# Vision tower kernel: tokens return to their order by products with the sorted rows stationary, then transposes; statistics by groups of tiles

## Chip, cores and metric

The kernel runs on one core of one Trainium2 chip, as a single launch. The metric is device time in microseconds (us). An execution's time is somewhat longer than its span in the trace, which runs from the first to the last recorded instruction.

## What is computed

1,152 tokens (32 images of 36 patches) of 128 values go through two layers. In the first layer's feed-forward part every token is sent to one of 64 experts, in the second layer's to one of 8. Around the change the computation is this, for each of the two expert stages:

```python
order = stable_argsort(expert_of_token)
sorted_rows = x[order]
y_sorted = expert(sorted_rows)
y = y_sorted[inverse(order)]
h = y * scale_of_token + residual
h = (h - mean(h)) / sqrt(var(h) + 1e-5)
```

The first stage's `h` goes into the second layer's attention (8 heads of causal, kernel-feature attention in blocks of 32 tokens). The second stage's `h` is the kernel's output.

## The kernel before

The tokens are nine tiles of 128 (`NT` = 9). PE, DVE, ACT, POOL and SP each have a program written out by hand, and they wait for each other by counting semaphores. An engine's order is the order in which its code is written.

Both expert stages sort the tokens by expert with products by 0/1 matrices, run the experts over windows of the sorted columns, and collect the results in the columns of `B[5]`. `columns_to_rows` (L676) transposes these nine tiles into PSUM, and ACT's `rows_out` (L1170) copies them to `yrows`: slots on the partitions, 128 values beside each other. DVE's `make_unperm` (L1749) makes nine 0/1 matrices `unperm[s]`, one for each tile of slots: row = slot, column = token.

The way back is `unsort(r, i)` (L633; `r` = 0 in the first stage, 1 in the second). For tile `i` of tokens, PE adds up nine products, each with 128 columns of `unperm[s]` as the stationary operand and `yrows[:, s]` as the moving one:

```python
for s_ in range(NT):
    last = nc.tensor.matmul(ps[:, o:o + 128], unperm[s_][:, i * 128:(i + 1) * 128], yrows[:, s_, :],
                            start=(s_ == 0), stop=(s_ == NT - 1))
```

The result has tokens on the partitions. Three PSUM banks take turns. DVE's `unsort_and_norm` (L1767) follows tile by tile: combine with the residual (`scalar_tensor_tensor`, L1772), `bn_stats`, `bn_aggr` and the addition of eps (`tile_stats`, L1757), then POOL's power -0.5 (L1419), and the scaling (`tile_norm`, L1763) of the tile before, so that POOL's step lies beside DVE's next tile.

In the first stage (r = 0) PE does tiles 0 to 4, then `tokens_T(0)` (three transposes of finished tiles, which ACT copies to `xT`), tile 5, and then the first units of the next layer between the last tiles. A unit is `project_features(g, h, side)` (L758): two products of 384 columns into two PSUM banks. ACT takes both signs of its first half (`relu_parts`, L1211), and DVE multiplies them with the second half (`product`, L1840, two instructions). Two pairs of banks take turns, so unit n waits until DVE is done with unit n - 2. `between` (L1856) has DVE do the first three units' products between its last tiles; then comes a memset of `gk4` (L1968), and the loop over the other units. `gram` (L768) and the `beta` products (L932) follow for each head and once.

In the second stage (r = 1) PE's way back comes after the shared expert's products (`shared_down`, L985), and is PE's last work. DVE's last scaling lets SP store the output (L369).

Of the kernel before, what the change touches and what calls it, by code (L numbers as in the profile page):

```python
# [31 lines left out]
NT = 9  # L32
N = NT * 128
# [33 lines left out]
def vit_kernel(nc, A, out, stop=99, dbg=None):  # L67
    with ExitStack() as ctx:
# [116 lines left out]
        def sems(*names):  # L185
            for n in names:
# [6 lines left out]
        sems("parts_high", "parts_rest", "parts_mid", "parts_low", "oh_ready", "rank_ps", "cnt_ready", "start_ps", "route_cols", "rows_ps", "pair_cols", "late_ps", "slots_ready", "pairs_ps", "pairs_ready",  # L193
             "perm_made", "perm_used", "unperm_made", "unsort_ps", "unsort_used", "tile_var", "tile_rstd", "hb_ready", "twice_ready", "sorted_ready", "win_ps", "upper_ps", "win_copied", "upper_copied", "upper_ready", "merged", "u_ready", "cell_ready", "first_cells", "ov0_ready", "yT_ps",
             "accs_copied", "hn_ready", "posrow_ready", "late_slots", "late_row_ps", "upper_made", "frac_ready")
# [67 lines left out]
        for g in range(3):  # L263
            if g:
                UNITS += [("sum", g - 1, 1)]
            for h in range(NH):
# [3 lines left out]
                if h == 4:  # L270
# [10 lines left out]
                 (6, 0), (7, 0), (6, 1), (8, 0), (7, 1), (8, 1)]  # L281
        NORM = {bk: NT + n + 1 for n, bk in enumerate(NORMS)}
        ACT_HALVES = {3: (0, 1), 4: (0, 1), 5: (0, 1), 6: (1,), 7: (1,), 8: (1,)}

        SHARED = [(i, *cg) for i, cg in enumerate([(c, g) for c in range(4) for g in range(2)] + [(c, 2) for c in range(4)])]

        UNSORT_BANK = [2, 5]
        XT_BANK = [7, 4, 3]

# [22 lines left out]
        def _(sp):  # L312
# [25 lines left out]
            if stop > 3:  # L338
                for dst, n in ((sw1, "sw1"), (sw2, "sw2")):
                    load(dst, A[n], "in_ffn")  # L340
                sp.wait_ge(S["win_copied"], (HG + LG) * GRP)
                sp.wait_ge(S["upper_copied"], HG * GRP)
                sp.wait_ge(S["ov0_ready"], 1)
                load(w_heads, A["qkw"], "in_heads")

                sp.wait_ge(S["unsort_ps"], NT)
# [26 lines left out]
        def _(pe):  # L373
# [258 lines left out]

            def unsort(r, i):  # L633

                n = r * NT + i
                if i >= 3:
                    pe.wait_ge(S["unsort_used"], n - 2)
                o = (UNSORT_BANK[r] + i % 3) * 512
                for s_ in range(NT):
                    if i == 0:  # L640
                        pe.wait_ge(S["unperm_made"], r * NT + s_ + 1)
                    last = nc.tensor.matmul(ps[:, o:o + 128], unperm[s_][:, i * 128:(i + 1) * 128], yrows[:, s_, :],  # L642
                                            start=(s_ == 0), stop=(s_ == NT - 1))
                post(last, "unsort_ps")

            def expert_windows(w, late, p):
# [78 lines left out]
            pe.wait_ge(S["accs_copied"], 1)  # L725
            for i in range(4):
                unsort(0, i)
            if stop == 3:
                for i in range(4, NT):
                    unsort(0, i)  # L730
                return
# [10 lines left out]

            unsort(0, 4)
            tokens_T(0)
            unsort(0, 5)

# [169 lines left out]
            for g in range(3):  # L916
                for h in range(NH):
# [3 lines left out]
                    if g and h == 0:  # L921
                        gram(g - 1, NH - 1)
                    if g == 0 and h < 2:
                        unsort(0, 6 + 2 * h)
                    if g == 0 and h == 1:
# [12 lines left out]
                    if g and h == 0:  # L938
                        values(g - 1, 0)
                        values(g - 1, 1)  # L940
                    if g == 0 and h == 0:
                        unsort(0, 7)
                    if h:
# [105 lines left out]
            pe.wait_ge(S["accs_copied"], 2)  # L1049
            for i in range(NT):  # L1050
                unsort(1, i)

        @block.scalar
        def _(act):
# [101 lines left out]
            def copy_windows(p):  # L1156
# [3 lines left out]
                for g in range(HG + LG):  # L1160
# [7 lines left out]
                    at = following  # L1168

            def rows_out(r):  # L1170
                act.wait_ge(S["yT_ps"], r + 1)
                post(nc.scalar.activation(B[4][:, 0:N], ps[:, 1536:1536 + N], ACT.Copy), "accs_copied")
# [33 lines left out]
            for c in (slice(0, 2), slice(HD, HD + 1)):  # L1206
                nc.scalar.activation(w_heads[:, :, c], w_heads[:, :, c], ACT.Copy, scale=-1.0).then_inc(S["edges_ready"], 1)
            if stop == 3:
                return
# [163 lines left out]
            act.wait_ge(S["top_ready"], 1)  # L1373
            post(nc.scalar.activation(wtop[:], wtop[:], ACT.Exp), "wtop_exp")

        @block.gpsimd
        def _(pool):
# [39 lines left out]
            def tile_inv_sqrt(n, i):  # L1417
                pool.wait_ge(S["tile_var"], n)
                post(nc.gpsimd.tensor_tensor(rstd[:, i:i + 1], rstd[:, i:i + 1], mhalf[:, 0:1], ALU.pow), "tile_rstd")  # L1419

            def unsort(n0):
                for i in range(NT):
                    tile_inv_sqrt(n0 + i + 1, i)

            pool.wait_ge(S["accs_copied"], 1)
            for s_, sign in ((0, 1.0), (1, -1.0)):
                nc.gpsimd.memset(featT[:, :, s_, :, 32], sign).then_inc(S["signs_set"], 1)
            unsort(0)
            for b, k in NORMS:
# [4 lines left out]
            if stop > 4:  # L1434
                pool.wait_ge(S["sh_early_done"], 2)
                pool.wait_ge(S["perm_used"], 2 * NT)
                post(nc.gpsimd.tensor_tensor(HB[:, 0:6, :], HB[:, 0:6, :], sh_early.rearrange("p (t d) -> p t d", d=128), ALU.add),
                     "sh_added")
                unsort(3 * NT)

        @block.vector
        def _(dve):
# [323 lines left out]

            def unsort_and_norm(r, n0, name, between=lambda i: None):  # L1767

                for i in range(NT):
                    dve.wait_ge(S["unsort_ps"], r * NT + i + 1)  # L1770
                    o = (UNSORT_BANK[r] + i % 3) * 512
                    done(dve, nc.vector.scalar_tensor_tensor(HA[:, i, :], ps[:, o:o + 128], scl[:, i:i + 1], HB[:, i, :],  # L1772
                                                             ALU.mult, ALU.add), "unsort_used")
                    tile_stats(HA, i)
                    if i:
                        post(tile_norm(HA, i - 1, n0 + i), name)
                    between(i)
                post(tile_norm(HA, NT - 1, n0 + NT), name)

# [75 lines left out]

            def between(i):  # L1856
                if i >= 6:
                    product(0, (i - 6) // 2, i % 2, 0)
                    product(0, (i - 6) // 2, i % 2, 1)

# [219 lines left out]
            dve.wait_ge(S["sh_added"], 1)  # L2080
            unsort_and_norm(1, 3 * NT, "y_final")

# [105 lines left out]
```

## Time and profile before

| what | value |
| --- | --- |
| median of 3 runs | 556.23 us (555.02 to 557.11) |
| profiled execution, its own time | 555.2 us |
| its span | 553.4 us |
| PE matmul busy | 468.7 us, 85% |
| DVE busy | 398.1 us, 72% |
| ACT busy | 210.1 us, 38% |
| POOL busy | 57.8 us, 10% |
| mean granted TensorE clock | 0.967 |

Busy times are of one engine; engines overlap, and the shares don't add up to a whole. The path that sets the end goes from engine to engine: by the page's chain it is 44% PE, 36% DVE, 8% issue, 5% ACT. A matmul's recorded duration includes its passage through the array, so neighbouring matmuls overlap in the records, and their spacing is what they take of a stream. A product in f32 leaves two matmul records and two weight-load records (PEld), a transpose in f32 one of each.

### The profile page before, as it was taken

What the parts mean: (1) busy time and instruction counts of PE and PEld (TensorE: products, weight loads), DVE (VectorE), ACT (ScalarE), POOL (GpSimd) and SP (SyncE); (2) the same over time, 40 slices, a digit from 0 to 9 for tenths busy, and PEclk for the clock granted to TensorE, in tenths of its full rate; (3) what the DMA queues carried; (4) which work ended last, traced back from release to release, by engine and by line L of the source; (5) the groups of instructions that cost most, each with busy time, mean ns of one, the idle gap of its engine ahead of it and who ended that gap; (6) DMA issues with size and microseconds to landing.
All of it is one profiled execution on the core that took longest, in us unless ns stands there. A gap on an engine that the chain in (4) does not pass through costs nothing.

```text
span 553.4 us, 12175 instructions
## 1 busy us (share of the span) xinstructions
PE 468.7 (85%) x4843; PEld 318.0 (57%) x4851; DVE 398.1 (72%) x1017; ACT 210.1 (38%) x439; POOL 57.8 (10%) x88
## 2 busy tenths in 40 slices
PE   6989777789979889899996889788636799999996
PEld 3555443347922239697543444455435667699995
DVE  0469997798859996555558998999999748224474
ACT  1126812345594425314543343334123452334420
POOL 0010022104006000120000000011000330100012
PEclk9999999989989999999999899999787999999998
DMA  7999000000030000004000000000000440000001
GB/s 246 431 414 197 4 1 2 0 1 2 2 115 1 0 2 1 1 2 153 1 2 0 3 1 1 3 3 2 1 3 1 156 153 1 1 1 0 3 1 43
DMA packets 5783, 27.07 MB, mean 49 GB/s; under 512 B 864, under 2 KB 3552, under 8 KB 4832
## 3 DMA queue, kind: packets, MB, share of 16 engines
q1 hardware_dynamic: 5728, 26.30, 13.5%
q8 instruction: 39, 0.64, 0.5%
q14 instruction: 16, 0.13, 0.1%
HBM read 25.71 MB, written 0.59 MB: 48 GB/s over the span
## 4 chain that ended last, share of the span: by engine, by line
PE 44%; DVE 36%; issue 8%; ACT 5%; DMA 2%; POOL 1%; SPq 1%; DVEq 1%; ACTq 0%; POOLq 0%
PE ps L642 6%; PE ps L1022 5%; PE ps L627 5%; DVE regA L1849 5%; DVE lower L1926 5%; DVE k L1924 4%; PE ps L765 4%; PE ps L667 4%; PE ps L766 3%; PE ps L1034 2%; DVE regA L1829 2%; DMA regA<-in_patches 2%; DVE HA L1461 2%; PE ps L987 2%; PE ps L899 2%
## 5 line engine op out<-in xcount | busy, mean ns | idle before, releaser
L1849 DVE SCALAR_TENSOR_TENSOR regA<-ps,regW 128x384 f32<-128x384 f32 x96 | 49.0, 553 | 15.6 <-ACT regW L1216 14.8
L765 PE MATMUL ps<-regW 128*128 128x384 f32 x96 | 43.0, 530 | 15.5 <-DVE regA L1849 13.1
L1216 ACT ACTIVATE regW<-ps 128x384 f32<-128x384 f32 x48 | 23.6, 491 | 72.9 <-PE ps L766 72.9
L1829 DVE COPY_PREDICATED regA<-ball,ps 128x768 f32<-128x768 int32 x45 | 40.6, 1039 | 4.5 <-ACT ball L1195 4.5
L766 PE MATMUL ps<-regW 128*128 128x384 f32 x96 | 39.2, 491 | 0.0
L2071 DVE TENSOR_TENSOR regA<-ps,regA 128x512 f32<-128x512 f32 x16 | 11.1, 691 | 34.2 <-ACT regA L1346 34.2
L1419 POOL TENSOR_TENSOR rstd<-rstd,mhalf 128x1 f32<-128x1 f32 x36 | 20.6, 571 | 118.3 <-DVE rstd L1761 94.4
L707 PE MATMUL ps<-ohs,regA 128*128 128x384 bf16 x96 | 25.8, 353 | 7.6 <-DVE regA L1829 1.2
L1926 DVE TENSOR_TENSOR lower<-lower,k 128x30 f32<-128x30 f32 (+14 forms) x90 | 29.8, 331 | 3.1
L765 PEld LDWEIGHTS ps<-regW 128*128 128x128 f32 x96 | 15.0, 191 | 29.5 <-DVE regA L1849 21.7
L667 PE MATMUL ps<-ball,regW 128*128 x256 | 30.8, 279 | 1.1 <-DVE ball L1834 0.6
L1164 ACT ACTIVATE ball<-ps 128x128 f32 x80 | 22.2, 277 | 24.6 <-PE ps L667 16.0
L1022 PE MATMUL ps<-ball,regW 128*128 x256 | 31.1, 275 | 0.5 <-issue 0.5
L1924 DVE TENSOR_TENSOR k<-lower 128x30 f32<-128x30 f32 (+14 forms) x90 | 30.0, 333 | 2.0
L667 PEld LDWEIGHTS ps<-ball,regW 128*128 128x128 f32 x256 | 29.5, 191 | 2.7 <-issue 2.6
L1022 PEld LDWEIGHTS ps<-ball,regW 128*128 128x128 f32 x256 | 29.8, 192 | 1.1 <-issue 1.1
L627 PE MATMUL ps<-ball 128*128 128x384 bf16 x162 | 27.5, 326 | 0.0
L401 PE MATMUL ps<-zb,oneb 128*128 128x512 bf16 x116 | 27.3, 379 | 0.2
L782 PEld LDWEIGHTS ps<-regA 128*32 128x32 f32 x1152 | 17.9, 112 | 15.3 <-issue 11.9
L766 PEld LDWEIGHTS ps<-regW 128*128 128x128 f32 x96 | 18.4, 191 | 12.9 <-issue 0.3
L1195 ACT ACTIVATE ball<-ball,cst 128x1152 int32<-128x1152 f32 x15 | 18.8, 1255 | 17.0 <-DVE regA L1829 16.9
L1795 DVE COPY regA<-ps 128x128 f32 x64 | 18.6, 291 | 9.2 <-DVE regA L1795 1.8
(312 smaller groups left out, 937.2 us busy)
## 6 DMA issues: line engine op xcount, KB each, us to landing
regW<-in_w SPq DMA_DIRECT2D x3, 2048.0 KB, 7.8
regW<-in_wd SPq DMA_DIRECT2D x1, 4096.0 KB, 18.8
regW<-in_wu SPq DMA_DIRECT2D x1, 4096.0 KB, 28.7
regA<-in_tab SPq DMA_DIRECT2D x2, 1024.0 KB, 18.4
regW<-in_qkw SPq DMA_DIRECT2D x1, 1544.0 KB, 6.5
regA<-in_patches SPq DMA_DIRECT2D x1, 1296.0 KB, 10.8
regA<-in_patches SPq DMA_DIRECT2D x1, 972.0 KB, 12.2
cst<-in_consts SPq DMA_DIRECT2D x1, 878.0 KB, 9.3
```

What stands on the lines that cost most here:

```text
L401: nc.tensor.matmul(ps[:, o:o + 512], oneb[:], zb[:], start=True, stop=True)
L627: last = nc.tensor.matmul(ps[:, 1536 + g * 512:1536 + g * 512 + 384], parts[i][:, t * 128:(t + 1) * 128], perms[t % 4][:, g * 384:(g + 1) ...
L642: last = nc.tensor.matmul(ps[:, o:o + 128], unperm[s_][:, i * 128:(i + 1) * 128], yrows[:, s_, :], start=(s_ == 0), stop=(s_ == NT - 1))
L667: last = nc.tensor.matmul(ps[:, o:o + 128], wt, B[4][:, bass.ds(at[i], 128)], start=True, stop=True)
L707: nc.tensor.matmul(ps[:, o:o + 384], tab_hi[:, w:w + 128], ohs[:, cols_], start=True, stop=False)
L765: nc.tensor.matmul(unit_at(n, 0, 384), w[:, HD + 1:TURNS], x, start=True, stop=True)
L766: post(nc.tensor.matmul(unit_at(n, 1, 384), w[:, 0:2 * HD], x, start=True, stop=True), "unit_ps")
L1022: last = nc.tensor.matmul(ps[:, o:o + 128], wt, B[4][:, bass.ds(starts[k % 4], 128)], start=True, stop=True)
L1829: post(nc.vector.copy_predicated(dst, m.unsqueeze(1).to_broadcast([128, 2, 384]), src), "tab_used")
L1849: ins = nc.vector.scalar_tensor_tensor(featT[:, r % 6, low, :, 0 if side else 33:32 if side else 65], unit_at(n, 1, 384).rearrange("p (c t ...
L1924: own(nc.vector.tensor_tensor(t, lower3[:, 0:j, j:j + 1].to_broadcast([128, j, n]), lower3[:, j:j + 1, j + 1:32].to_broadcast([128, j, n]) ...
L1926: own(nc.vector.tensor_tensor(rest_, rest_, t, ALU.add))
```

## The change

The operands of the way back change places. `yrows[:, s]` is stationary, and several tiles' columns of `unperm[s]` move past it in one product: three groups of three tiles for r = 0, groups of four, three and two tiles for r = 1 (`UNSORT`). The result has the 128 values on the partitions. ACT copies each group from PSUM to `unsorted` (in `B[3]`), PE transposes it tile by tile into another bank (`unsort_rows`), and only then DVE has its rows. The transposes of a group are issued after the third product of the next one, those of the last group at the end. All products of r = 0 now come before `tokens_T(0)` and the first unit. DVE does combine, statistics, aggregate and eps for a group before the next step, POOL takes the power for a group at once, and the scalings come right behind it; of the units' products only the first lies in `between`. ACT has three copies more in each stage, written before `tokens_T(0)` for r = 0 and as its last work for r = 1. SP's load of w1 waits for three groups where it waited for nine tiles. The semaphore counts follow.

```diff
--- before.py
+++ after.py
         UNSORT_BANK = [2, 5]
+        UNSORT = [[(0, 3), (3, 6), (6, 9)], [(0, 4), (4, 7), (7, 9)]]
+        unsorted = B[3][:, 0:N].rearrange("p (t n) -> p t n", n=128)
+
+        def unsort_place(r, k, rows):
+
+            return (UNSORT_BANK[r] + ((2, 1, 0)[k] if rows else k % 2)) * 512
+
...
-            def unsort(r, i):
-
-                n = r * NT + i
-                if i >= 3:
-                    pe.wait_ge(S["unsort_used"], n - 2)
-                o = (UNSORT_BANK[r] + i % 3) * 512
+            def unsort(r, k):
+
+                a, b = UNSORT[r][k]
+                o = unsort_place(r, k, False)
+                if k == 2:
+                    pe.wait_ge(S["unsort_cols"], 3 * r + 1)
                 for s_ in range(NT):
-                    if i == 0:
+                    if k == 0:
                         pe.wait_ge(S["unperm_made"], r * NT + s_ + 1)
-                    last = nc.tensor.matmul(ps[:, o:o + 128], unperm[s_][:, i * 128:(i + 1) * 128], yrows[:, s_, :],
+                    if k and s_ == 3:
+                        unsort_rows(r, k - 1)
+                    last = nc.tensor.matmul(ps[:, o:o + (b - a) * 128], yrows[:, s_, :], unperm[s_][:, a * 128:b * 128],
                                             start=(s_ == 0), stop=(s_ == NT - 1))
                 post(last, "unsort_ps")
+
+            def unsort_rows(r, k):
+
+                a, b = UNSORT[r][k]
+                pe.wait_ge(S["unsort_cols"], 3 * r + k + 1)
+                o = unsort_place(r, k, True)
+                for t in range(a, b):
+                    last = nc.tensor.transpose(ps[:, o + (t - a) * 128:o + (t - a + 1) * 128], unsorted[:, t, :], I)
+                post(last, "unsort_rows")
 
             def expert_windows(w, late, p):
 
@@ -723,11 +741,10 @@
...
             columns_to_rows(0)
             spare_products(5)
             pe.wait_ge(S["accs_copied"], 1)
-            for i in range(4):
-                unsort(0, i)
+            for k in range(3):
+                unsort(0, k)
+            unsort_rows(0, 2)
             if stop == 3:
-                for i in range(4, NT):
...
-            unsort(0, 4)
             tokens_T(0)
-            unsort(0, 5)
...
-                    if g == 0 and h < 2:
-                        unsort(0, 6 + 2 * h)
...
-                    if g == 0 and h == 0:
-                        unsort(0, 7)
...
             pe.wait_ge(S["accs_copied"], 2)
-            for i in range(NT):
-                unsort(1, i)
+            for k in range(3):
+                unsort(1, k)
+            unsort_rows(1, 2)
...
+            def unsorted_columns(r, k):
+                a, b = UNSORT[r][k]
+                act.wait_ge(S["unsort_ps"], 3 * r + k + 1)
+                o = unsort_place(r, k, False)
+                post(nc.scalar.activation(unsorted[:, a:b, :], ps[:, o:o + (b - a) * 128].rearrange("p (t n) -> p t n", n=128), ACT.Copy),
+                     "unsort_cols")
...
-            def unsort(n0):
-                for i in range(NT):
-                    tile_inv_sqrt(n0 + i + 1, i)
+            def unsort(r, n0):
+                for k, (a, b) in enumerate(UNSORT[r]):
+                    pool.wait_ge(S["tile_var"], n0 + k + 1)
+                    post(nc.gpsimd.tensor_tensor(rstd[:, a:b], rstd[:, a:b], mhalf[:, a:b], ALU.pow), "tile_rstd")
...
-            def unsort_and_norm(r, n0, name, between=lambda i: None):
-
-                for i in range(NT):
-                    dve.wait_ge(S["unsort_ps"], r * NT + i + 1)
-                    o = (UNSORT_BANK[r] + i % 3) * 512
-                    done(dve, nc.vector.scalar_tensor_tensor(HA[:, i, :], ps[:, o:o + 128], scl[:, i:i + 1], HB[:, i, :],
-                                                             ALU.mult, ALU.add), "unsort_used")
-                    tile_stats(HA, i)
-                    if i:
-                        post(tile_norm(HA, i - 1, n0 + i), name)
-                    between(i)
-                post(tile_norm(HA, NT - 1, n0 + NT), name)
+            def unsort_and_norm(r, n0, name, between=lambda k: None):
+
+                for k, (a, b) in enumerate(UNSORT[r]):
+                    dve.wait_ge(S["unsort_rows"], 3 * r + k + 1)
+                    o = unsort_place(r, k, True)
+                    for i in range(a, b):
+                        post(nc.vector.scalar_tensor_tensor(HA[:, i, :], ps[:, o + (i - a) * 128:o + (i - a + 1) * 128], scl[:, i:i + 1],
+                                                            HB[:, i, :], ALU.mult, ALU.add), "unsort_used")
+                    for i in range(a, b):
+                        dve.wait_ge(S["unsort_used"], r * NT + i + 1)
+                        last = nc.vector.bn_stats(stats[:, i, :], HA[:, i, :])
+                    step(last)
+                    for i in range(a, b):
+                        last = nc.vector.bn_aggr(mv[:, i, :], stats[:, i, :])
+                    step(last)
+                    post(nc.vector.tensor_scalar(rstd[:, a:b], mv[:, a:b, 1], EPS, None, ALU.add), "tile_var")
+                    between(k)
+                    for i in range(a, b):
+                        post(tile_norm(HA, i, n0 + k + 1), name)
 
             route(E0, 0, 2, 128)
...
-            def between(i):
-                if i >= 6:
-                    product(0, (i - 6) // 2, i % 2, 0)
-                    product(0, (i - 6) // 2, i % 2, 1)
+            def between(k):
+                if k == 2:
+                    product(0, 0, 0, 0)
...
-                    if g == 0 and i < 3:
+                    if g == 0 and i < 1:
```

PE at the first reordering, from behind the fourth tile on, before (`ps<-ball,regW` and the like in L642 are the reordering's products, L740 is `tokens_T`, L765 and L766 are a unit):

```order
L642 MATMUL ps<-ball 128x128 x4
L740 MATMUL ps<-cst,HA 128x128 [waits h2_ready]
L740 MATMUL ps<-cst,HA 128x128 x2
L642 MATMUL ps<-ball,regW 128x128 [waits unsort_used]
L642 MATMUL ps<-ball,regW 128x128 x3
L642 MATMUL ps<-ball,fifth 128x128
L642 MATMUL ps<-ball 128x128 x4
L765 MATMUL ps<-regW 128x384 [waits xT_done,edges_ready,in_qkv]
L766 MATMUL ps<-regW 128x384
L642 MATMUL ps<-ball,regW 128x128 [waits unsort_used]
L642 MATMUL ps<-ball,regW 128x128 x3
L642 MATMUL ps<-ball,fifth 128x128
```

and now, from the third group's middle on (L651 are the products, L661 the new transposes, L757 is `tokens_T`, L780 and L781 are a unit):

```order
L651 MATMUL ps<-fifth,ball 128x384
L651 MATMUL ps<-ball 128x384 x4
L661 MATMUL ps<-cst,ball 128x128 [waits unsort_cols]
L661 MATMUL ps<-cst,ball 128x128 x2
L757 MATMUL ps<-cst,HA 128x128 [waits h2_ready]
L757 MATMUL ps<-cst,HA 128x128 x2
L780 MATMUL ps<-regW 128x384 [waits xT_done,edges_ready,in_qkv]
L781 MATMUL ps<-regW 128x384
L780 MATMUL ps<-regW 128x384
L781 MATMUL ps<-regW 128x384
L780 MATMUL ps<-regW 128x384 [waits unit_used]
L781 MATMUL ps<-regW 128x384
```

The products no longer alternate with units and `tokens_T`; a wait for ACT's copy (`unsort_cols`) stands before the last transposes, and `tokens_T(0)` and the first unit's wait for `xT_done` follow each other.

DVE at the end of the first reordering, before (L1849 is a unit's product):

```order
L1849 SCALAR_TENSOR_TENSOR regA<-ps,regW 128x12x32 [waits relu_done] x2
L1772 SCALAR_TENSOR_TENSOR HA<-ps,scl,HB 128x128 [waits unsort_ps]
L1759 BN_STATS stats<-HA 128x6 [waits unsort_used]
L1760 BN_AGGR mv<-stats 128x2 [waits dve_step]
L1761 TENSOR_SCALAR rstd<-mv 128x1 [waits dve_step]
L1765 TENSOR_SCALAR HA<-HA,mv,rstd 128x128 [waits tile_rstd]
L1849 SCALAR_TENSOR_TENSOR regA<-ps,regW 128x12x32 [waits relu_done] x2
L1765 TENSOR_SCALAR HA<-HA,mv,rstd 128x128 [waits tile_rstd]
L1968 MEMSET gk 128x1024
L1849 SCALAR_TENSOR_TENSOR regA<-ps,regW 128x12x32 [waits relu_done,l1_step]
```

and now (L1797 is the combine, L1789 the scaling, L1880 a unit's product):

```order
L1797 SCALAR_TENSOR_TENSOR HA<-ps,scl,HB 128x128 [waits unsort_rows]
L1797 SCALAR_TENSOR_TENSOR HA<-ps,scl,HB 128x128 x2
L1801 BN_STATS stats<-HA 128x6 [waits unsort_used] x3
L1804 BN_AGGR mv<-stats 128x2 [waits dve_step]
L1804 BN_AGGR mv<-stats 128x2 x2
L1806 TENSOR_SCALAR rstd<-mv 128x3 [waits dve_step]
L1880 SCALAR_TENSOR_TENSOR regA<-ps,regW 128x12x32 [waits relu_done] x2
L1789 TENSOR_SCALAR HA<-HA,mv,rstd 128x128 [waits tile_rstd] x3
L1999 MEMSET gk 128x1024
L1880 SCALAR_TENSOR_TENSOR regA<-ps,regW 128x12x32 [waits relu_done,l1_step]
```

Three pairs of unit products lay between the last tiles; one does now, and the memset stands between the first and the second unit's.

DVE at the end of the program, now:

```order
L1804 BN_AGGR mv<-stats 128x2 [waits dve_step]
L1804 BN_AGGR mv<-stats 128x2 x2
L1806 TENSOR_SCALAR rstd<-mv 128x3 [waits dve_step]
L1789 TENSOR_SCALAR HA<-HA,mv,rstd 128x128 [waits tile_rstd] x3
L1797 SCALAR_TENSOR_TENSOR HA<-ps,scl,HB 128x128 [waits unsort_rows]
L1797 SCALAR_TENSOR_TENSOR HA<-ps,scl,HB 128x128
L1801 BN_STATS stats<-HA 128x6 [waits unsort_used] x2
L1804 BN_AGGR mv<-stats 128x2 [waits dve_step]
L1804 BN_AGGR mv<-stats 128x2
L1806 TENSOR_SCALAR rstd<-mv 128x2 [waits dve_step]
L1789 TENSOR_SCALAR HA<-HA,mv,rstd 128x128 [waits tile_rstd] x2
```

The scaling of the middle group stands ahead of the last group's combine, and the last group's steps come in twos.

## Rows read from the trace of the kernel before

**Rows 1.** The page, busy time, share of the span and instructions

```profile
PE 468.7 (85%) x4843; PEld 318.0 (57%) x4851; DVE 398.1 (72%) x1017; ACT 210.1 (38%) x439; POOL 57.8 (10%) x88
```

**Rows 2.** Chain of waits at the end: start us, us, engine, written tile, line

```profile
529.91 16.09 PE ps L642 x144
```

**Rows 3.** Chain of waits at the first reordering

```profile
229.32 10.31 PE ps L642 x90
239.63 0.33 PE ps L740 x3
...
252.41 0.52 PE ps L740 x3
...
254.22 0.82 PE ps L782 x48
...
255.51 0.65 PE ps L765 x2
```

**Rows 4.** Timeline of the end: start us, us, engine, line, operation, written<-read, count

```profile
529.75 1.06 PE L642 MATMUL ps<-ball,regW 128*128 128x128 f32 x8
...
548.04 0.35 DVE L1772 SCALAR_TENSOR_TENSOR HA<-ps,scl,HB 128x128 f32<-128x128 f32 x1 [0.67 <-PE ps L642]
...
548.97 0.15 DVE L1761 TENSOR_SCALAR rstd<-mv 128x1 f32<-128x1 f32 x1
...
549.21 0.58 POOL L1419 TENSOR_TENSOR rstd<-rstd,mhalf 128x1 f32<-128x1 f32 x1 [1.43 <-DVE rstd L1761]
549.83 0.35 DVE L1765 TENSOR_SCALAR HA<-HA,mv,rstd 128x128 f32<-128x128 f32 x1 [0.44 <-POOL rstd L1419]
550.20 0.35 SPq L369 DMA_DIRECT2D out<-HA  x1
```

**Rows 5.** Chain of waits behind the first reordering

```profile
256.81 1.91 PE ps L749 x18
...
287.04 1.73 PE ps L807 x4
```

**Rows 6.** The page, costliest groups: busy us, mean ns, idle before

```profile
L1164 ACT ACTIVATE ball<-ps 128x128 f32 x80 | 22.2, 277 | 24.6 <-PE ps L667 16.0
```

**Rows 7.** Timeline of the first reordering, ACT behind tokens_T

```profile
240.00 0.49 ACT L1258 ACTIVATE regW<-ps 128x384 f32<-128x384 f32 x1 [9.44 <-PE ps L740]
```

**Rows 8.** Timeline of DVE, an earlier normalization of four tiles

```profile
96.82 1.11 DVE L1461 TENSOR_SCALAR HA<-HB,mv,rstd 128x128 f32<-128x128 f32 x4 [0.61 <-POOL rstd L1386]
97.85 0.86 DVE L1449 BATCH_NORM_STATS2 stats<-HB 128x6 f32<-128x128 f32 x4
98.75 0.38 DVE L1452 BATCH_NORM_AGGREGATE mv<-stats 128x2 f32<-128x6 f32 x4
```

**Rows 9.** Groups of POOL by form: busy us, mean ns, idle before

```profile
L1419 POOL TENSOR_TENSOR rstd<-rstd,mhalf 128x1 f32<-128x1 f32 x36 | 20.6, 571 | 118.3 <-DVE rstd L1761 94.4 <-DVE rstd L1956 23.8
...
L1386 POOL TENSOR_TENSOR rstd<-rstd,mhalf 108x3 f32<-108x3 f32 x3 | 2.5, 848 | 12.7 <-DVE rstd L1454 12.7
```

**Rows 10.** Timeline behind the first reordering, a memset and a unit

```profile
254.60 0.91 DVE L1968 MEMSET gk<- 128x1024 f32 x1 [0.16 <-issue]
...
255.35 0.81 PE L765 MATMUL ps<-regW 128*128 128x384 f32 x2
...
257.37 1.02 DVE L1849 SCALAR_TENSOR_TENSOR regA<-ps,regW 128x384 f32<-128x384 f32 x2 [0.80 <-ACT regW L1216]
```

**Rows 11.** Windows of PE: stretch, length, busy, granted clock, DMA share, GB/s

```profile
256.00:288.00 32.00, 31.47 (x450) 1.00 0.09 35
300.00:304.00 4.00, 1.82 (x5) 1.00 0.00 0
304.00:308.00 4.00, 4.00 (x54) 0.59 0.02 4
348.00:356.00 8.00, 4.75 (x120) 1.00 0.01 2
```

**Rows 12.** Line 642, its instructions: shortest, median and longest, ns

```profile
L642 PEld LDWEIGHTS ps<-ball,regW x144: 186/192/192, 229.3 to 546.5; 128*128 128x128 f32 x144
```

More of the change, by code:

```diff
@@ L193, in vit_kernel @@
         sems("parts_high", "parts_rest", "parts_mid", "parts_low", "oh_ready", "rank_ps", "cnt_ready", "start_ps", "route_cols", "rows_ps", "pair_cols", "late_ps", "slots_ready", "pairs_ps", "pairs_ready",
-             "perm_made", "perm_used", "unperm_made", "unsort_ps", "unsort_used", "tile_var", "tile_rstd", "hb_ready", "twice_ready", "sorted_ready", "win_ps", "upper_ps", "win_copied", "upper_copied", "upper_ready", "merged", "u_ready", "cell_ready", "first_cells", "ov0_ready", "yT_ps",
+             "perm_made", "perm_used", "unperm_made", "unsort_ps", "unsort_cols", "unsort_rows", "unsort_used", "tile_var", "tile_rstd", "hb_ready", "twice_ready", "sorted_ready", "win_ps", "upper_ps", "win_copied", "upper_copied", "upper_ready", "merged", "u_ready", "cell_ready", "first_cells", "ov0_ready", "yT_ps",
              "accs_copied", "hn_ready", "posrow_ready", "late_slots", "late_row_ps", "upper_made", "frac_ready")
@@ L281, in vit_kernel @@
                  (6, 0), (7, 0), (6, 1), (8, 0), (7, 1), (8, 1)]
-        NORM = {bk: NT + n + 1 for n, bk in enumerate(NORMS)}
+        NORM = {bk: 3 + n + 1 for n, bk in enumerate(NORMS)}
         ACT_HALVES = {3: (0, 1), 4: (0, 1), 5: (0, 1), 6: (1,), 7: (1,), 8: (1,)}
@@ L344, in _ @@
                 load(w_heads, A["qkw"], "in_heads")
-                sp.wait_ge(S["unsort_ps"], NT)
+                sp.wait_ge(S["unsort_ps"], 3)
                 load(w1, A["w1"], "in_ffn2")
@@ L725, in _ @@
             pe.wait_ge(S["accs_copied"], 1)
-            for i in range(4):
-                unsort(0, i)
+            for k in range(3):
+                unsort(0, k)
+            unsort_rows(0, 2)
             if stop == 3:
-                for i in range(4, NT):
-                    unsort(0, i)
                 return
@@ L1207, in _ @@
                 nc.scalar.activation(w_heads[:, :, c], w_heads[:, :, c], ACT.Copy, scale=-1.0).then_inc(S["edges_ready"], 1)
+            for k in range(3):
+                unsorted_columns(0, k)
             if stop == 3:
@@ L1374, in _ @@
             post(nc.scalar.activation(wtop[:], wtop[:], ACT.Exp), "wtop_exp")
+            for k in range(3):
+                unsorted_columns(1, k)
         @block.gpsimd
@@ L1427, in _ @@
                 nc.gpsimd.memset(featT[:, :, s_, :, 32], sign).then_inc(S["signs_set"], 1)
-            unsort(0)
+            unsort(0, 0)
             for b, k in NORMS:
@@ L1438, in _ @@
                      "sh_added")
-                unsort(3 * NT)
+                unsort(1, 3 + 2 * NT)
         @block.vector
@@ L1854, in product @@
                     post(ins, "unit_used")
-            def between(i):
-                if i >= 6:
-                    product(0, (i - 6) // 2, i % 2, 0)
-                    product(0, (i - 6) // 2, i % 2, 1)
+            def between(k):
+                if k == 2:
+                    product(0, 0, 0, 0)
+                    product(0, 0, 0, 1)
             dve.wait_ge(S["twice_ready"], 1)
@@ L2080, in _ @@
             dve.wait_ge(S["sh_added"], 1)
-            unsort_and_norm(1, 3 * NT, "y_final")
+            unsort_and_norm(1, 3 + 2 * NT, "y_final")
 def pack(a):
```

## The prediction

> **What bounds the kernel now.** I read the page first: PE is busy 85% of the span [rows 1], which alone says nothing about the two places that change. So I read the chain of waits there. At the end of the program the chain is PE alone for 16 us [rows 2], and then the last tile's steps one after the other. At the first reordering it is PE again [rows 3]: 90 records in one row, then four times 18 more among other PE work. Both reorderings lie wholly on the path. A product of 128 by 128 in f32 leaves two records, so each reordering is 162 records (9 tiles x 9 products x 2); the chain gives 144 in 16.09 us, 0.112 us each, 18.1 us per reordering. [Rows 4] show what follows the last product. The stream starts at 529.75 and 18.1 us later is 547.85; DVE's last combine starts at 548.04, so the handover costs 0.2, and 2.14 us of single steps lead to the last scaled tile at 550.18 and the store at 550.20.
>
> **The product stream.** The new products move 384 columns (at the end 512, 384 and 256) past one loaded `yrows` tile. Two records with 384 columns take 0.65 us [rows 3], four with 512 take 1.73 us [rows 5]: 0.325 and 0.4325 each. Against 0.112 for 128 columns that is 2.9 and 3.9 times the time for 3 and 4 times the columns. Time goes by columns, and the columns stay the same. First reordering: 54 x 0.325 = 17.55 us, 0.55 less than 18.1. Second: 18 x 0.4325 + 18 x 0.325 + 18 x 0.218 (half of 512, an estimate; the bounds are 0.217 and two short ones, 0.224) = 17.6, 0.5 less.
> The trace shows too why the short ones weren't dear: the 18 records with only 8 columns take 1.91 us, 0.106 each [rows 5], so a weight load's price is there anyway and 128 columns just fill it. A rule speaks for the change. The Trainium skill, "TensorE: Matmul & The Clock Gate", section "Back-to-back issue gap", gives some 81 ns sustained for 128 columns and 131 for 512, four times the columns for 1.6 times the time. By it, as an estimate, a reordering would shrink from 18.1 to about 8.5 us and the kernel would get over 10 us faster; [rows 3, 5] disagree for f32, and the sum goes by them.
>
> **The transposes** are new on PE: nine per reordering. Three take 0.33 us in a row [rows 3], so 1.0 us. Net, PE's work per reordering grows by about 0.45 us.
>
> **The end of the program.** PE starts the stream as before (shared products run until then). Products and the seven transposes that lie between them take 17.6 + 0.77 = 18.35 us against 18.1, so the last product comes 0.25 us later. Then, in place of one DVE wait: 0.2 us to ACT; a copy of 256 columns, 0.39 (between 0.28 for 128 [rows 6] and 0.49 for 384 [rows 7], its bounds); 0.04 and two transposes from a standing start, 0.41 (three took 0.52, one 0.33). The rows are there at 549.15, 1.1 us later than now.
> But DVE isn't free yet. The middle group's transposes come after the third long product of the last group, so they end at about 545.65. Its DVE work is in batches: three tiles' combine 0.87 us (0.35 and 0.26 for each further one, as the norms), statistics 0.69, aggregate 0.36, add 0.15 [rows 4, 8], POOL's power over three columns 0.85 instead of 0.57 [rows 9], three norms 0.86, and small gaps. That ends near 549.65, and the last group's combine stands behind the norms on DVE. So it starts 1.6 us later than now.
> The last group has two tiles: combine 0.61, statistics 0.52, aggregate 0.30, add 0.19, power 0.79 with its gap (0.71 for two columns, an estimate between 0.57 and 0.85), norms 0.66. That is 3.07 us against 2.14, +0.9. **Term one: +2.5 us** (bounds 1.7 with nothing in DVE's way and a cheap power, 3.3 with the dearer ends). The store itself stays 3.2 us long.
>
> **The first reordering.** Now the tiles' products alternate with PE's first four feature units (`project_features`, 1.30 us each) and the transposes of `tokens_T`, so ACT's copies and DVE's features run under products. Now to the fifth unit PE needs 26.2 us (229.3 to 255.5) [rows 3], of which some 0.5 is waiting. Afterwards all products come first and nothing is left to lie under:
> work is 17.55 + 0.26 (the standing start now in the 10.31) + 1.0 + 4 x 1.30 + three `tokens_T` 1.05 + `gram` 0.82 = 25.9 us. Waits: (a) for ACT's copy of the third group, 0.2 + 0.49 + 0.04 = 0.73; (b) the same for xT after `tokens_T(0)` [rows 7], 0.73, today hidden by the sixth tile's products; (c) the third unit needs the first one's bank, 3.1 us after that began (start 255.35, DVE's pair 257.37 to 258.39 in [rows 10]), and two units fill 2.6, so 0.5; (d) the fourth needs the second's. DVE does the first unit's pair, then three norms 0.86, then the memset 0.91 of `gk4` [rows 10], and only then the second unit's pair 1.02. It ends 5.9 us after the first unit's start where PE is ready at 4.75, so 1.2 with the handover. Sum 25.9 + 3.2 = 29.0 against 26.2, **term two: +2.8 us** (bounds 1.6 if (d) is hidden, 3.6 if each handover costs 0.2 more). From the fifth unit on both orders are alike and PE runs on nearly full [rows 11], so nothing there gives it back; after that each stage starts from PE's or DVE's last result.
> What was hidden and is costed at nothing: DVE's batches of the first two groups (they lie under 5.85 us of products each; were they longer they would delay the combine behind them, which is what happens at the end of the program), and POOL's fewer powers (3 instead of 9, under PE). SP's load of w1 starts 4 us earlier and is needed only in the second expert stage.
>
> **Sum.** +2.8 + 2.5 = +5.3 us on the profiled execution's 555.2 is 560.5. The three timed runs' median is 1.0 above that execution, which gives 561.5; I take 561.0 between them. About 0.5% (2.8 us) is what a measurement here can tell from no change.
>
> **Rivals.**
> (1) The clock falls. After the change 248 to 256 has PE busy some 5 of 8 us. In one place 1.8 busy of 4 us was followed by 4 us at a granted clock of 0.59, near the lower of the two levels; in another it was busy 4.7 of 8, and the clock stayed at 1.00 [rows 11]. My stretch is nearer the second. If it falls, 4 us at 0.59 cost 1.6 us and up to 3 if it lasts: 563.
> (2) Term two is given back: the DVE part after 291 starts from values that don't hang on the fifth unit. For it speaks only that the later chain is mostly DVE's; against it, PE is busy 31.5 of the 32 us from 256 to 288 [rows 11]. Then only term one is left: 558.5, within 0.5%.
> (3) The other side, faster. A long record costs no more than the weight load that goes with it, whose own records last 0.19 us [rows 12], longer than the 0.112 between products. Then a reordering is 54 x 0.19 = 10.4 us, 7.7 less; with 5.3 + 1.05 for all that else changes, the sum is -9 us, 547. It decides the sign below 0.275 us for a 384-column record: 108 records must save 6.4 us, 0.06 each, against the 0.335 of three short ones. The trace has 0.325 [rows 3]. The rule of the Trainium skill cited above points to this rival.
>
> **How the numbers follow.** My forecast 0.77 (its own range 559 to 563.5); the clock 0.09; given back 0.09; long products cheap 0.05, for the part of it that passes the deciding point 0.04. Slower by over 0.5% (above 559.0): 0.83, from most of the forecast and the clock. Within: 0.13, from the second rival and the low end of mine. Faster: 0.04. The range 557.5 to 564.5 takes in both near rivals.
>
> **What would show it.** After: product records near 0.325 and 0.4325 us apart; nine transposes of 0.11; at the first reordering two PE waits of 0.7 on ACT, then one of 0.5 and one of 1.2 on DVE's features, and the fifth unit 2.8 us later; at the end the last combine about 1.6 us later and 3.1 us from it to the last norm, its wait ended by the middle group's norms. The forecast is wrong if long records come below 0.275, if the fifth unit starts less than 1.5 us later, or if the second attention stage takes a different length from there on.

## The result, and the profile after

The changed kernel takes 560.89 us (median of 5 runs, 560.07 to 561.74), against 556.23 (median of 5 runs, 555.02 to 557.11); the ratio is 1.009 with a 95% interval of 1.0071 to 1.011. It is slower by 4.7 us. The profiled execution's span is 558.3 us, 4.9 more than before.

The page of the kernel after: busy time and share of the span per engine.

```profile
span 558.3 us, 11769 instructions
PE 475.3 (85%) x4653; PEld 306.0 (55%) x4653; DVE 392.5 (70%) x1005; ACT 212.9 (38%) x445; POOL 52.5 (9%) x76
```

POOL and DVE have less to do than in [rows 1], PE has 190 matmul records fewer, and the kernel is slower. PE's busy time is 6.6 us more, but only 1.7 us of that lie at the two changed places; 3.7 us lie in the unchanged code before the first reordering, where the mean granted clock was 0.96 instead of 0.98. So the reason has to be read from the chain, not from the sums. The chain of waits at the first reordering, after (start, length, what; L651 products, L661 new transposes, L1186 ACT's copy of a group, L757 `tokens_T`, L780 and L781 a unit, L1880 a unit's product on DVE, L1789 scalings, L1999 the memset, L797 `gram`):

```profile
228.55 8.01 PE ps L651 x24
236.56 0.33 PE ps L661 x3
236.88 5.81 PE ps L651 x18
242.69 0.33 PE ps L661 x3
243.02 3.89 PE ps L651 x12
...
246.93 0.50 ACT ball L1186
...
247.47 0.55 PE ps L661 x3
248.02 0.34 PE ps L757 x3
...
248.39 0.50 ACT regW L1279
248.88 0.14 issue
249.02 0.88 PE ps L780 x2
249.90 0.66 PE ps L781 x2
...
250.59 0.50 ACT regW L1237
...
251.11 1.02 DVE regA L1880 x2
...
252.56 0.34 DVE HA L1789
252.90 0.16 issue
253.06 0.92 DVE gk L1999
...
254.01 1.03 DVE regA L1880 x2
...
255.08 0.91 PE ps L780 x2
...
257.94 0.65 PE ps L780 x2
```

The fifth unit in the timeline, after:

```profile
257.77 0.81 PE L780 MATMUL ps<-regW 128*128 128x384 f32 x2
```

The products are one block of PE, 18 records of 384 columns in 5.81 us. Behind them the chain leaves PE three times, where in [rows 3] it hardly did: for a copy by ACT, for the next copy, and from 250.59 on for 4.5 us through ACT and DVE. The fifth unit starts 29.2 us after the first product (257.77 less 228.55), against 26.0 before (255.35, [rows 10], less 229.32, [rows 3]). PE stands idle for 2.6 us of this stretch, before it was 0.5. SP's load of w1 now falls into this stretch, but ACT's copies of 384 columns take 0.50 us in the chain, as the one of 0.49 in [rows 7].

The timeline of the end, after. It answers to [rows 4]; POOL's and DVE's steps now come for two tiles at once.

```profile
532.66 3.60 PE L651 MATMUL ps<-regW,ball 128*128 128x512 f32 x8
...
550.54 0.85 POOL L1447 TENSOR_TENSOR rstd<-rstd,mhalf 128x3 f32<-128x3 f32 x1 [3.86 <-DVE rstd L1806]
551.05 0.38 ACT L1186 ACTIVATE ball<-ps 128x256 f32<-128x256 f32 x1 [3.72 <-PE ps L651]
551.43 0.86 DVE L1789 TENSOR_SCALAR HA<-HA,mv,rstd 128x128 f32<-128x128 f32 x3 [0.97 <-POOL rstd L1447]
...
551.49 0.44 PE L661 MATMUL ps<-cst,ball 128*128 128x128 f32 x2 [0.47 <-ACT ball L1186]
552.21 0.60 DVE L1797 SCALAR_TENSOR_TENSOR HA<-ps,scl,HB 128x128 f32<-128x128 f32 x2
552.73 0.48 DVE L1801 BATCH_NORM_STATS2 stats<-HA 128x6 f32<-128x128 f32 x2
...
553.77 0.70 POOL L1447 TENSOR_TENSOR rstd<-rstd,mhalf 128x2 f32<-128x2 f32 x1 [2.38 <-DVE rstd L1806]
554.50 0.60 DVE L1789 TENSOR_SCALAR HA<-HA,mv,rstd 128x128 f32<-128x128 f32 x2 [0.81 <-POOL rstd L1447]
555.13 0.35 SPq L376 DMA_DIRECT2D out<-HA  x1
```

The last transposes end at 551.93, but DVE starts the combine at 552.21, with no idle time in brackets: it comes straight from the middle group's scalings. The stream starts at 532.66 here, so the store is 22.5 us behind it, 2.0 us more than the 20.45 of [rows 4].

The four stretches, before and after (first product of a reordering = its first record in the timeline):

| stretch | before, us | after, us | difference |
| --- | --- | --- | --- |
| start to the first reordering (code unchanged) | 229.32 | 228.55 | -0.77 |
| first product to the fifth unit | 26.03 | 29.22 | +3.19 |
| fifth unit to the second reordering's first product | 274.40 | 274.89 | +0.49 |
| first product to the store | 20.45 | 22.47 | +2.02 |

The first and the third row are no losses of the change. The first stretch took 228.4 to 230.9 us in the thirteen traces of this case. The third has three parts: from the fifth unit to DVE's third `from_lanes` (the end of the second attention stage's last solve) 171.6 us before and 171.5 after; from there to the first expert's products 54.7 and 55.3; and 48.1 in both to the second reordering. The middle part took 54.6 to 55.6 us in the eight traces whose kernels don't have the memset early (an edit described below).

### The profile page after: what moved, and what is told of

Same layout as the page of the kernel before. It is cut to its first block, busy times and chain, and to the rows that moved or that the text cites. A ratio compares the mean times of both kernels' runs of the same rounds, so it can differ in the third digit from the quotient of the medians.

```text
span 558.3 us, 11769 instructions
## 1 busy us (share of the span) xinstructions
PE 475.3 (85%) x4653; PEld 306.0 (55%) x4653; DVE 392.5 (70%) x1005; ACT 212.9 (38%) x445; POOL 52.5 (9%) x76
## 4 chain that ended last, share of the span: by engine, by line
PE 45%; DVE 35%; issue 9%; ACT 6%; DMA 2%; POOL 1%; SPq 1%; DVEq 1%; ACTq 0%; POOLq 0%
PE ps L651 6%; PE ps L1033 5%; DVE regA L1880 5%; PE ps L634 5%; DVE lower L1957 4%; PE ps L780 4%; DVE k L1955 4%; PE ps L685 4%; PE ps L781 3%; PE ps L1045 2%; DMA regA<-in_patches 2%; DVE regA L1860 2%; DVE HA L1485 2%; PE ps L998 2%; PE ps L914 2%
## 5 line engine op out<-in xcount | busy, mean ns | idle before, releaser
L1880 DVE SCALAR_TENSOR_TENSOR regA<-ps,regW 128x384 f32<-128x384 f32 x96 | 49.0, 553 | 18.7 <-ACT regW L1237 17.9
L780 PE MATMUL ps<-regW 128*128 128x384 f32 x96 | 43.1, 531 | 17.5 <-DVE regA L1880 14.5
L781 PE MATMUL ps<-regW 128*128 128x384 f32 x96 | 39.3, 492 | 0.0
L780 PEld LDWEIGHTS ps<-regW 128*128 128x128 f32 x96 | 15.1, 191 | 32.8 <-DVE regA L1880 23.9
L408 PE MATMUL ps<-zb,oneb 128*128 128x512 bf16 x120 | 29.3, 391 | 0.0
L797 PEld LDWEIGHTS ps<-regA 128*32 128x32 f32 x1152 | 17.9, 112 | 15.5 <-issue 11.4
L781 PEld LDWEIGHTS ps<-regW 128*128 128x128 f32 x96 | 18.3, 190 | 12.9 <-issue 0.3
L797 PE MATMUL ps<-regA 128*32 128x65 f32 x1152 | 21.9, 226 | 1.7 <-DVE regA L1880 1.7
```

Source lines behind the costliest of these rows:

```text
L408: nc.tensor.matmul(ps[:, o:o + 512], oneb[:], zb[:], start=True, stop=True)
L780: nc.tensor.matmul(unit_at(n, 0, 384), w[:, HD + 1:TURNS], x, start=True, stop=True)
L781: post(nc.tensor.matmul(unit_at(n, 1, 384), w[:, 0:2 * HD], x, start=True, stop=True), "unit_ps")
L797: last = nc.tensor.matmul(ps[32 * b:32 * b + 32, o:o + 65], f[:, s_, c, 0:32], f[:, s_, c, :], start=(s_ == 0), stop=(s_ == 1))
L1880: ins = nc.vector.scalar_tensor_tensor(featT[:, r % 6, low, :, 0 if side else 33:32 if side else 65], unit_at(n, 1, 384).rearrange("p (c t ...
```

## The experiments

"The mark" below is the fifth unit's start, counted from the first product of the first reordering; "the end" is the store, counted from the first product of the second.

### The change at one place only

PE's part of `first_only`, against the change:

```diff
-            for k in range(3):
-                unsort(1, k)
-            unsort_rows(1, 2)
+            for i in range(NT):
+                unsort_short(1, i)
```

`first_only` has the old order, operands and steps at the end (DVE's and POOL's code alike); `second_only` has them at the first reordering.

> The new scheme at the first reordering only, the old one at the end. In the change's trace the fifth unit starts 29.2 us after the first product of the first reordering, before it was 26.0. My theory (two separate losses that add): 29.2 here, 20.45 us from the first product to the store at the end as before, and the time 3.2 us over before, about 559.4. Rival (one common cause, such as PE's clock, its extra work, or a second attention stage that gets longer): the loss is not local, so the stretch from the fifth unit to the second reordering is longer than before's 274.4 us by more than 1 us, or the fifth unit comes less than 29 us after.

Measured: 559.21 us, ratio to before 1.0081 (1.0057 to 1.0104). Mark 29.2, end 20.45, and 274.9 us between.

> The old scheme at the first reordering, the new one at the end. My theory: 26.0 us from the first product to the fifth unit as before, 22.5 us from the first product of the second reordering to the store (before 20.45), the time 2.0 us over before, about 558.2, and the two kernels' losses add up to the change's 4.7. Rival: most of the change's loss at the end comes from what the first reordering leaves behind; then the end takes under 21.5 us here.

Measured: 557.81 us, ratio 1.0047 (1.0031 to 1.0064). Mark 26.0, end 22.5, and 274.6 between. Each place loses by itself what it loses in the change, to 0.05 us, and the other place has its old length. By the stages there is no common cause. The times are less exact: the two ratios stand for 4.5 and 2.6 us, more together than the 4.7 of the change, which itself lost 6.0 when it was run again (`after_again`, below); the intervals of the two are 2.6 and 1.8 us wide.

### The memset between the first two units' products

The memset of `gk4` moves to where DVE is idle, ahead of the first combine:

```diff
+            nc.vector.memset(gk4[:], 0.0)
             dve.wait_ge(S["twice_ready"], 1)
             unsort_and_norm(0, 0, "h2_ready", between)
...
-            own(nc.vector.memset(gk4[:], 0.0))
             for g in range(3):
```

> The change with DVE's memset of gk4 (0.91 us) moved from between the first two units' products to before the first combine, where DVE idles 8 us. My theory: the fourth unit's wait falls from 1.0 us to under 0.2, the fifth unit starts 28.2 us after the first product instead of 29.2, and the time is about 560.0. Rival (the wait is made by something else, such as ACT's relu parts or the scalings alone): the fifth unit stays at 29.2.

The timeline of `memset_early`, whose stream starts at 228.47: DVE's second pair, the fourth unit and the fifth.

```profile
251.96 0.85 DVE L1789 TENSOR_SCALAR HA<-HA,mv,rstd 128x128 f32<-128x128 f32 x3
...
252.73 1.01 DVE L1880 SCALAR_TENSOR_TENSOR regA<-ps,regW 128x384 f32<-128x384 f32 x2
...
253.82 0.89 PE L780 MATMUL ps<-regW 128*128 128x384 f32 x2
...
256.49 0.81 PE L780 MATMUL ps<-regW 128*128 128x384 f32 x2
```

The fourth unit has no idle time in brackets any more, and the mark is 28.0: the local part of the theory holds. The time does not: 561.46 us, ratio 1.0114 (1.0094 to 1.0133). So I ran the change itself and this kernel side by side.

> The change unaltered, run beside the next kernel on the same chip. From the first product to the fifth unit 29.2 us, from the second reordering's first product to the store 22.5; what the stretch between them takes tells how far it varies by itself (so far 54.5 to 56.5 us between the last solve and the shared products' end, the granted clock being the one thing seen to differ). Time 560.9.

> The change with the memset of gk4 in DVE's idle time, once more. In the first run the fifth unit came 1.2 us earlier (28.0 us after the first product), but the time did not fall. Theory: the 1.2 us are real and that run lost them to a lower granted clock behind the third solve; then the time here is 0.5 to 1.5 us under the unaltered change of this call, about 559.8. Rival: the earlier start always runs into a slower stretch later, and both times are the same within 0.3 us.

Measured: 561.59 us, ratio 1.0109 (1.009 to 1.0129), for the change; 561.74 us, ratio 1.0117 (1.0097 to 1.0137), with the memset early. As the rival said, the medians are the same within 0.15 us; six runs that spread over 2 to 2.6 us would not by themselves exclude a gain of 0.5. The traces show where 1.0 to 1.2 us of the gain go. From the third `from_lanes` of DVE to the first expert's products the change took 55.3 us in both its traces, the early memset 56.5 and 56.4. The windows over that stretch, of `after_again` and then of `memset_early_again` (stretch, length, PE busy, granted clock, DMA share, GB/s):

```profile
431.30:486.60 55.30, 49.32 (x671) 0.97 0.21 78
```

```profile
429.60:485.90 56.30, 51.21 (x672) 0.92 0.21 76
```

The same 671 or 672 records keep PE busy for 1.9 us longer, at a granted clock of 0.92 instead of 0.97: a longer part of it was at 1.2 GHz rather than 2.4. One place of it, the same 64 short products in the timelines of the two:

```profile
442.85 1.12 PE L860 MATMUL ps<-regW,ball 32*32 32x65 f32 x64
```

```profile
442.51 1.96 PE L860 MATMUL ps<-regW,ball 32*32 32x65 f32 x64
```

The granted clock is 1.00 under the first and 0.50 under the second. Why the low level comes back there in both runs of this kernel isn't settled, and the mean clock alone doesn't give the length: `half_columns` (below) took 54.6 us at 0.96. The three kernels that have the memset early and units between the products as well took 54.6 to 55.9, so it isn't a fixed price of an earlier start.

### The scalings in front of the last combine

```diff
                     between(k)
-                    for i in range(a, b):
-                        post(tile_norm(HA, i, n0 + k + 1), name)
+                    if r == 0:
+                        for i in range(a, b):
+                            post(tile_norm(HA, i, n0 + k + 1), name)
+                    elif k:
+                        for i in range(*UNSORT[r][k - 1]):
+                            post(tile_norm(HA, i, n0 + k), name)
+                if r == 1:
+                    for i in range(*UNSORT[r][2]):
+                        post(tile_norm(HA, i, n0 + 3), name)
```

> The change with the scalings of a group at the end of the program moved behind the next group's statistics, so that the last combine does not stand behind three scalings. My theory: the last combine starts when its transposes are there, 19.3 us after the first product instead of 19.55, the three scalings lie beside POOL's power, and the store comes 0.25 us earlier, 22.2 instead of 22.47. Rival (POOL's power and DVE's own chain set the end, whatever stands before the combine): 22.47 as it is.

The timeline of DVE at the end of `scale_later`, whose stream starts at 534.42:

```profile
553.72 0.61 DVE L1797 SCALAR_TENSOR_TENSOR HA<-ps,scl,HB 128x128 f32<-128x128 f32 x2 [0.48 <-PE ps L661]
554.25 0.47 DVE L1801 BATCH_NORM_STATS2 stats<-HA 128x6 f32<-128x128 f32 x2
...
555.12 1.53 DVE L1789 TENSOR_SCALAR HA<-HA,mv,rstd 128x128 f32<-128x128 f32 x5
```

Now DVE idles 0.48 us for the transposes, the combine starts 19.3 us after the stream, and the end is 22.25 where the change has 22.5: 0.2 us, as expected. One run took 561.73 us, which says nothing on 0.2.

### The end without the copy and the transposes

`no_detour` has no `unsorted_columns` and no `unsort_rows` for r = 1, and DVE reads the products' own bank. It leaves out the transposition, so the values stand in the wrong places; PE's third group waits for DVE's use of the first group's bank instead of ACT's copy. DVE's part:

```diff
-                    dve.wait_ge(S["unsort_rows"], 3 * r + k + 1)
-                    o = unsort_place(r, k, True)
+                    dve.wait_ge(S["unsort_rows" if r == 0 else "unsort_ps"], 3 * r + k + 1)
+                    o = unsort_place(r, k, r == 0)
```

> The change without ACT's copies and PE's transposes at the end of the program: DVE combines the product's result as it lies (it leaves out the transposition, so values stand in the wrong places). My theory (the loss at the end is the detour: 0.77 us of transposes, 1.05 of copy and handovers, and DVE's middle group that comes late behind it; long products and batched statistics cost 0.2): the store 20.6 us after the first product, against 22.47 and 20.45 before. Rival (the batches of two and three tiles on DVE and POOL are the loss): over 21.3 us.

The timeline of the end, with a stream that starts at 534.76:

```profile
551.47 0.86 DVE L1789 TENSOR_SCALAR HA<-HA,mv,rstd 128x128 f32<-128x128 f32 x3 [0.97 <-POOL rstd L1447]
552.38 0.61 DVE L1797 SCALAR_TENSOR_TENSOR HA<-ps,scl,HB 128x128 f32<-128x128 f32 x2
...
555.31 0.35 SPq L376 DMA_DIRECT2D out<-HA  x1
```

The end is 20.55, against 20.45 before and 22.5 in the change. The batched statistics and the long products together cost 0.1 us, and that is a balance: the last combine starts 17.6 us behind the stream's start, 0.7 earlier than in [rows 4], and the steps from it to the store take 2.9 us, 0.8 longer. The detour through ACT and back through PE, with what it does to DVE's order, costs 1.9. This is from one trace each.

### Products of 64 columns

```diff
-                    last = nc.tensor.matmul(ps[:, o:o + 128], unperm[s_][:, i * 128:(i + 1) * 128], yrows[:, s_, :],
+                    last = nc.tensor.matmul(ps[:, o:o + 64], unperm[s_][:, i * 128:(i + 1) * 128], yrows[:, s_, 0:64],
```

(in the kernel before, at both reorderings; it leaves out the second half of each token's values)

> The kernel before with products of 64 columns instead of 128 in both reorderings (it leaves out the second half of each token's values in the way back). My reading of the profile: a record of 128 columns is as dear as its weight load, so the spacing stays near 0.107 us and a reordering at the end stays over 17.3 us. Rival (time goes by columns alone): 0.056 us a record, 9 us a reordering.

The chain of waits at its end:

```profile
531.20 16.04 PE ps L642 x144
```

Half the columns, and 144 records take 16.04 us where 144 with 128 columns took 16.09 [rows 2]. A record with 64 or 128 f32 columns costs the same, 0.111 us here. Time doesn't go by columns below 128. So the short products waste next to nothing, and longer ones are paid by the column. That the price of the short record is its weight load's is not measured by itself: weight-load records last 0.19 us [rows 12]. It is not a price of every record, for the 48 of L782, whose stationary operand has 32 columns, go by in 0.82 us [rows 3].

### Units between the long products

PE does `tokens_T(0)` and the first three units inside and right behind the third group's products, ACT and DVE follow in that order, `tokens_T(2)` and `beta` come one unit later, and the memset is early. PE's part, cut:

```diff
-            for k in range(3):
-                unsort(0, k)
-            unsort_rows(0, 2)
+            unsort(0, 0)
+            unsort(0, 1)
...
+            unsort(0, 2, {1: lambda: tokens_T(0), 4: lambda: unit_early(0, 0, 0), 7: lambda: unit_early(0, 0, 1)})
+            unit_early(0, 1, 0)
+            unsort_rows(0, 2)
```

> The change with the first three units, tokens_T and their DVE products put between the third group's long products, and the memset moved to DVE's idle time; the long products, copies and transposes stay. beta's products come after the sixth unit instead of before it, so the mark is the end of both: before 30.6 us after the first product, in the change 33.8. My theory (of the 3.2 us lost at the first reordering some 2.5 are PE's waits because nothing is left to lie under, not its work): about 31.3 us, and the time about 2.5 us under the change, 558.4. Rival (the loss is PE's work: transposes and long products): above 33 us.

Its chain of waits (L653 products, L756 `tokens_T`, L663 transposes, L776 and L777 units):

```profile
243.65 0.65 PE ps L653 x2
244.30 0.65 PE ps L776 x2
244.95 0.65 PE ps L777 x2
245.59 1.94 PE ps L653 x6
247.53 0.65 PE ps L776 x2
248.17 0.65 PE ps L777 x2
248.82 1.29 PE ps L653 x4
250.11 0.65 PE ps L776 x2
```

In this part PE goes from products to units and back with nothing between. The seventh unit starts 32.1 us after the first product; it was 31.5 before and 34.7 in the change. The mark of the expectation (the end of `beta` and the sixth unit) is at 32.2, nearly 1 us later than expected, yet the next unit overlaps it. The time is 558.34 us, ratio 1.0048 (1.0033 to 1.0064). Of the 3.2 us lost at this place 2.7 went with the order. PE's idle time up to this unit is 0.6 us here (one wait, before the fifth unit), 2.6 in the change and 0.5 before, so 2.0 of the 2.7 were PE standing idle; the rest were the dearer starts behind each wait (see below). The 0.5 that stay are what the prediction put down as PE's net work, 0.45.

> The kernel with units between the long products at the first reordering, and the old scheme at the end. If the two theories hold, the mark at the first reordering is about 31.3 us (before 30.6), the end 20.45, and the time 0.7 us over before, 556.9, which a measurement can't tell from no change; the long products themselves give no gain. Rival (long products are cheaper once they are fed well): below 30.6 us and a time under 555.5.

Measured: 556.67 us, ratio 1.0032 (1.0015 to 1.0048). The end is 20.45. The seventh unit is 0.5 us later than before, and the stretch behind the third `from_lanes` took 55.0 us against 54.7. The medians differ by 1.0 us, most of which these two make up; the ratio stands for 1.8, with one run of 561.0 among twelve. The rival (a gain) is out.

> The units between the long products, the memset early, and the scalings behind the next group's statistics at the end: the cheapest form of the change found so far. Sum of the single effects on the change: fifth unit 25.9 us after the first product, seventh 32.1 instead of 34.7 (-2.7), the store 0.2 earlier: time 558.1, still 1.9 over before. Rival (the parts hide each other's waits, and the form comes level with before): under 556.5.

Measured: 558.5 us, ratio 1.0058 (1.004 to 1.0077), end 22.3. The single effects stand side by side in the trace (32.1 for the seventh unit, 0.2 less at the end), and the time is 3.1 us under the change in the same series, where 2.9 were forecast. But this cheapest form of the change at both places is still 3.2 us over before, not the 1.9 of the expectation, whose starting point was the change's first measurement. None of these forms beats the kernel before.

## Why the prediction was right

**The product stream.** 0.325 us for 384 columns was forecast, and 18 records take 5.81 us, 0.323. The 256-column records, an interpolation, lie 0.216 apart. The rival that a long record costs a weight load is out. The Trainium skill, "TensorE: Matmul & The Clock Gate", section "Back-to-back issue gap", gives a sustained spacing of some 81 ns for 128 columns and 131 for 512. These f32 records disagree with it: they lie 112 ns apart [rows 2] and 430 ns in the change's trace (0.4325 us in [rows 5]). The prediction's reason, that 128 columns just fill the price of a short record, is borne out by the products of 64 columns; that this price is the weight load's stays an inference.

**The transposes.** In a row 0.33 us for three and 0.44 for four, as forecast. Behind a wait three take 0.55.

**The first reordering** was put at +2.8 us and is +3.2. Each of the four waits is there, but they were put too high: PE idles 0.58 us for the third group's copy and 0.67 for xT (0.73 each forecast), 0.35 before the third unit (0.5) and 1.0 before the fourth (1.2), 2.6 in all and not 3.2. What the sum left out is the dearer start behind each of these waits. By the chain above, the three transposes take 0.55 us instead of 0.33 and a unit 1.54 (0.88 and 0.66) instead of 1.30, about 1.0 us in all; the sum had such a start for the first product alone. The two errors partly cancel and leave 0.4 us too little.

**The end** was put at +2.5 and is +2.0. The place of the wait was right, DVE's scalings of the middle group in front of the last combine. Its size was too large: the combine is 1.3 us late, not 1.6, because statistics and aggregates of three tiles came to 0.67 and 0.31 instead of 0.69 and 0.36 and the gaps were shorter; and the steps behind it took 2.9 us, not 3.07.

**The sum.** The misses of the two places nearly cancel, 5.3 us forecast and 5.2 found there. The medians differ by 4.7. That 561.0 comes so close to 560.89 is luck in part: it was 5.3 us on top of a base of 555.7, chosen between one execution and the median of 556.23.

**The rivals.** The clock stayed up where I feared for it:

```profile
248.00:252.00 4.00, 3.17 (x12) 1.00 0.84 332
252.00:256.00 4.00, 2.80 (x10) 1.00 0.39 168
```

In these windows of the kernel after PE is busy 6.0 of 8 us at a clock of 1.00, not "some 5". Term two was not given back: from the fifth unit to the third `from_lanes` the change took 171.5 us and before 171.6, so the second attention stage has its old length, which the prediction had made a test of itself. What lies behind that stage is less fixed than the prediction had it. The 1.2 us won with the early memset were lost again 170 us later, together with a lower granted clock.

## What to carry to other kernels

Before making f32 products longer, look whether their spacing is already that of their columns: at 128 columns it is here, and a record of 384 gains 0.01 us over three of 128. Swapping the operands turns the result round, and bringing it back costs a copy and a transpose on the path for the last group, however well the others hide. When a block of products is put together for its own sake, write down what used to run beneath its parts, and count for each wait that appears not only its length but the dearer start behind it: at the first reordering this made 2.7 of the 3.2 us, and PE's net work 0.5.

## What was unexpected about the hardware

A change of 1.2 us at 255 us in the program, real in two traces, was gone at the end of both, with PE at a granted clock of 0.92 instead of 0.97 over 56 us. That the clock is the whole cause is not shown. Traces of kernels with the same code in that stretch took from 54.6 to 56.5 us. A gain of about 1 us in this kernel is therefore read from its stage in the trace, and the time alone can't confirm it.
